# The whole prelu of three quads through ReLU and a VectorE pass, in place of dots on x

## The edit

Quads 5, 9 and 13 (the second quads of groups 1, 2 and 3) lose their dots on x. Their ReLU is taken with a scale and a bias by `size`, and then VectorE adds `slope` times the hidden values from the bank (`make_whole`, one instruction for each pair), so that the buffer holds the whole prelu but for its sign and the bias's linear part, which is in `row_const` already; `relu_dots` takes `whole_weights` for them. The bank of such a pair is given back to TensorE only when VectorE has read it. GpSimd makes the constants (`prepare_whole`). Beside that the order changes: the second spread of a group goes behind the dots on x of the group that follows, and the maximum of groups 1 and 2 is taken between the quadrants of VectorE's sums.

```diff
--- before.py
+++ after.py
@@ -46,6 +46,13 @@
 H_BANKS = 3
 EARLY_PAIRS = H_BANKS + 2
 W_HALF = TOKENS + 1
+WHOLE_QUADS = [5, 9, 13]
+WHOLE_PAIRS = [quad * 2 + i for quad in WHOLE_QUADS for i in range(2)]
+WHOLE_ROWS = [quad * QUAD + i for quad in WHOLE_QUADS for i in range(QUAD)]
 WARM_UPS = 10
 BIAS_BEHIND_PAIR = 2
 
@@ -101,6 +108,10 @@
         x_weights = sb("x_weights", [P, ROWS * USED + PLACES])
         relu_weights = sb("relu_weights", [P, PLACES * (USED + 1)])
         w2_lin = sb("w2_lin", [P, 1])
+        whole_weights = sb("whole_weights", [P, PLACES * (USED + 1)])
+        one_less_a, twice, sign = sb("one_less_a", [P, 1]), sb("twice", [P, 1]), sb("sign", [P, 1])
+        slope, size = sb("slope", [P, 1]), sb("size", [P, 1])
+        whole_bias = sb("whole_bias", [P, len(WHOLE_QUADS), QUAD])
         wx = sb("wx", [P, 2])
         wx_product = sb("wx_product", [P, 2, H])
         row_const = sb("row_const", [P, BLOCKS])
@@ -162,9 +173,9 @@
 
             return x_weights[:, row * USED:(row + 1) * USED]
 
-        def relu_dot_weights(place):
-
-            return relu_weights[:, place * USED:(place + 1) * USED]
+        def relu_dot_weights(weights, place):
+
+            return weights[:, place * USED:(place + 1) * USED]
 
         def slots_of(k):
             return slice(GROUP_START[k] - SPREAD_QUADS, GROUP_START[k] - SPREAD_QUADS + GROUP_QUADS[k])
@@ -193,6 +204,7 @@
         bias_summed, bias_ready, bias_placed = sem("bias_summed"), sem("bias_ready"), sem("bias_placed")
         wx_ready, x_weights_ready = sem("wx_ready"), sem("x_weights_ready")
         w2_scaled, w2_placed = sem("w2_scaled"), sem("w2_placed")
+        whole_step, whole_ready, made_whole = sem("whole_step"), sem("whole_ready"), sem("made_whole")
         const_summed, const_ready = sem("const_summed"), sem("const_ready")
         mask_scaled, mask_ready = sem("mask_scaled"), sem("mask_ready")
         w1a_copied, built, pool_scaled, pool_built = (
@@ -250,8 +262,29 @@
                                         of("w1a").unsqueeze(1).to_broadcast([P, QUAD, H]),
                                         ALU.add).then_inc(pool_built, 1)
 
+            def prepare_whole():
+                nc.gpsimd.tensor_scalar(one_less_a[:, :], of("a"), -1.0, 1.0, ALU.mult, ALU.add).then_inc(whole_step, 1)
+                nc.gpsimd.tensor_scalar(twice[:, :], of("a"), 1.0, 2.0, ALU.is_le, ALU.mult).then_inc(whole_step, 1)
+                pool.wait_ge(whole_step, 2)
+                nc.gpsimd.tensor_scalar(sign[:, :], twice[:, :], 1.0, -1.0, ALU.mult, ALU.add).then_inc(whole_step, 1)
+                pool.wait_ge(whole_step, 3)
+                nc.gpsimd.tensor_tensor(size[:, :], one_less_a[:, :], sign[:, :], ALU.mult).then_inc(whole_step, 1)
+                nc.gpsimd.tensor_tensor(slope[:, :], of("a"), sign[:, :], ALU.mult).then_inc(whole_step, 1)
+                own = whole_weights[:, :].rearrange("p (r s) -> p r s", s=USED + 1)[:, :, 0:USED:PLACES]
+                nc.gpsimd.tensor_tensor(own, of("w2").unsqueeze(2).to_broadcast([P, PLACES, PARTS]),
+                                        sign[:, :].unsqueeze(2).to_broadcast([P, PLACES, PARTS]), ALU.mult
+                                        ).then_inc(whole_step, 1)
+                pool.wait_ge(whole_step, 6)
+                pool.wait_ge(bias_ready, 1)
+                blocks = slice(WHOLE_QUADS[0] // PLACES, BLOCKS)
+                seconds = bias[:, :].rearrange("p (j r) -> p j r", r=BLOCK_ROWS)[:, blocks, QUAD:2 * QUAD]
+                nc.gpsimd.tensor_tensor(whole_bias[:, :, :], seconds,
+                                        size[:, :].unsqueeze(2).to_broadcast([P, len(WHOLE_QUADS), QUAD]), ALU.mult
+                                        ).then_inc(whole_ready, 1)
+
             nc.gpsimd.memset(x_weights[:, :], 0.0).then_inc(columns_zeroed, 1)
             nc.gpsimd.memset(relu_weights[:, :], 0.0).then_inc(columns_zeroed, 1)
+            nc.gpsimd.memset(whole_weights[:, :], 0.0).then_inc(columns_zeroed, 1)
             pool.wait_ge(first_loaded, 16)
             build_w(POOL_QUADS[0])
             pool.wait_ge(second_loaded, 16)
@@ -266,6 +299,7 @@
             build_w(POOL_QUADS[2])
             pool.wait_ge(mask_loaded, 16)
             mask_low_for(0)
+            prepare_whole()
             pool.wait_ge(const_ready, 1)
             mask_add_for(0)
             build_w(POOL_QUADS[3])
@@ -291,7 +325,14 @@
             def relus(quad):
                 for pair in range(quad * QUAD_PAIRS, (quad + 1) * QUAD_PAIRS):
                     act.wait_ge(h_ready, pair + 1)
+                    if pair == WHOLE_PAIRS[0]:
+                        act.wait_ge(whole_ready, 1)
                     for row in range(pair * PAIR, (pair + 1) * PAIR):
+                        if row in WHOLE_ROWS:
+                            at, i = divmod(WHOLE_ROWS.index(row), QUAD)
+                            done = nc.scalar.activation(relu[:, row, :], hidden_of(row), ACT.Relu,
+                                                        bias=whole_bias[:, at, i:i + 1], scale=size[:, :])
+                            continue
                         done = nc.scalar.activation(relu[:, row, :],
                                                     hidden_of(row), ACT.Relu,
                                                     bias=bias[:, row:row + 1])
@@ -360,6 +401,14 @@
                 block_cand = of("cand")[:, j * BLOCK_ROWS:(j + 1) * BLOCK_ROWS].rearrange("p (r g) -> p r g", g=QUAD)
                 nc.vector.tensor_scalar(own, block_cand.unsqueeze(3).to_broadcast([P, PLACES, QUAD, PARTS]),
                                         wx[:, 1:2], wx[:, 0:1], ALU.mult, ALU.add).then_inc(x_weights_ready, 1)
+
+            def make_whole(quad):
+                for pair in range(quad * QUAD_PAIRS, (quad + 1) * QUAD_PAIRS):
+                    rows = slice(pair * PAIR, (pair + 1) * PAIR)
+                    dve.wait_ge(relu_ready, pair + 1)
+                    nc.vector.scalar_tensor_tensor(
+                        relu[:, rows, :], hidden_bank(pair)[:, 0:PAIR * TOKENS].rearrange("p (r t) -> p r t", r=PAIR),
+                        slope[:, :], relu[:, rows, :], ALU.mult, ALU.add).then_inc(made_whole, 1)
 
             def mask_and_max(k):
                 dve.wait_ge(mask_ready, block_of(k) + 1)
@@ -448,15 +497,22 @@
             dve.wait_ge(const_summed, 1)
             nc.vector.tensor_scalar(row_const[:, :], const_ps, of("b2"), None, ALU.add).then_inc(const_ready, 1)
             build_w(12)
+            mask_and_max(0)
+            cut(0)
             for k in range(SPREAD_GROUPS):
-                mask_and_max(k)
-                cut(k)
+                make_whole(WHOLE_QUADS[k])
                 invert_totals(2 * k)
                 weighted_sums(2 * k)
                 if k == SPREAD_GROUPS - 1:
                     mask_and_max(k + 1)
-                invert_totals(2 * k + 1)
-                weighted_sums(2 * k + 1)
+                    invert_totals(2 * k + 1)
+                    weighted_sums(2 * k + 1)
+                else:
+                    invert_totals(2 * k + 1)
+                    weighted_sums(2 * k + 1, range(0, 2))
+                    mask_and_max(k + 1)
+                    weighted_sums(2 * k + 1, range(2, QUAD))
+                    cut(k + 1)
             copy_turned(3)
             mask_and_max(4)
             dve.wait_ge(weights_used, len(HALVES) * QUAD)
@@ -475,6 +531,8 @@
                 for pair in range(quad * QUAD_PAIRS, (quad + 1) * QUAD_PAIRS):
                     if quad in POOL_QUADS:
                         pe.wait_ge(pool_built, POOL_QUADS.index(quad) + 1)
+                    if pair - H_BANKS in WHOLE_PAIRS:
+                        pe.wait_ge(made_whole, WHOLE_PAIRS.index(pair - H_BANKS) + 1)
                     if pair >= EARLY_PAIRS + H_BANKS:
                         pe.wait_ge(relu_ready, pair - H_BANKS + 1)
                     elif pair >= EARLY_PAIRS:
@@ -520,7 +578,7 @@
                 pe.wait_ge(x_weights_ready, block_of(k) + 1)
                 if k == 0:
                     pe.wait_ge(bias_ready, 1)
-                elif quads.start == 0:
+                elif 0 in quads:
                     pe.wait_ge(max_ready, k)
                 for r in quads:
                     for g in range(QUAD):
@@ -536,8 +594,12 @@
                 last = GROUP_QUADS[k] - 1
                 for r in quads:
                     pe.wait_ge(relu_ready, (GROUP_START[k] + r + 1) * QUAD_PAIRS)
+                    weights = relu_weights
+                    if GROUP_START[k] + r in WHOLE_QUADS:
+                        pe.wait_ge(made_whole, (WHOLE_QUADS.index(GROUP_START[k] + r) + 1) * QUAD_PAIRS)
+                        weights = whole_weights
                     for g in range(QUAD):
-                        done = nc.tensor.matmul(scores(k, g), relu_dot_weights(place_of(k, r)),
```

(5 more changed lines are left out.)

## The computation

```python
B, T, D, H = 512, 200, 128, 128
cand_exp = broadcast_to(candidate[:, None, :], transformer_out.shape)
att_input = concatenate([transformer_out, cand_exp, transformer_out * cand_exp], axis=-1)
h = att_input @ W1 + b1
h = where(h >= 0, h, a * h)              # prelu, a = 0.25
scores = (h @ W2 + b2)[..., 0]
scores = where(mask, scores, -inf)
weights = softmax(scores, axis=-1)
y = einsum('bt,btd->bd', weights, transformer_out)
```

## Where the time went without the edit

| | before |
|---|---|
| time, median of 3 runs | 52.54 us (52.28 to 52.71) |
| the profiled execution's own time | 52.56 us |
| its span on the slowest core | 50.4 us |
| spans of the other cores | 49.9 to 50.4 us |
| TensorE busy | 45.0 us, 89% |
| VectorE busy | 31.0 us, 61% |
| ScalarE busy | 26.6 us, 53% |
| GpSimd busy | 27.5 us, 54% |
| chain that ended last, TensorE's share | 78% |
| mean granted TensorE clock | 0.985 to 1.000 of full speed |

### One profiled run, no edit

How to read it: one execution, slowest core, us unless ns; L and a number is a source line. 1 busy time by engine, 2 the same in 40 slices (tenths; PEclk the granted TensorE clock), 3 DMA queues, 4 the chain that set the end, 5 groups by cost and what they waited for, 6 DMA issues and landing times.

```text
span 50.4 us, 1496 instructions; the slowest of 8 cores (49.9 to 50.4 us)
## 1 busy us (share of the span) xinstructions
PE 45.0 (89%) x550; PEld 33.1 (66%) x550; DVE 31.0 (61%) x166; ACT 26.6 (53%) x78; POOL 27.5 (54%) x36
## 2 busy tenths in 40 slices
PE   2999619999999999999999999999999999999600
PEld 1335316859875996976679699566988657578300
DVE  3007909999994362967946099497436927975230
ACT  0381000399990499695019969800896903827200
POOL 5209809999439829999991899993069200000000
PEclk9999999999999999999999999999999999999999
DMA  0499799999999999999976888761000000000000
GB/s 0 81 283 132 167 313 293 288 312 319 282 388 355 310 338 345 294 382 315 302 189 183 235 204 224 214 159 54 0 0 0 0 0 0 13 0 8 12 5 2
DMA packets 2770, 8.83 MB, mean 175 GB/s; under 512 B 419, under 2 KB 1452, under 8 KB 2508
## 3 DMA queue, kind: packets, MB, share of 16 engines
q1 hardware_dynamic: 2474, 8.50, 57.3%
q10 hardware_dynamic: 290, 0.24, 2.1%
HBM read 8.71 MB, written 0.03 MB: 173 GB/s over the span
## 4 chain that ended last, share of the span: by engine, by line
PE 78%; DMA 12%; SPq 2%; DVE 1%; issue 1%
PE h_bank L488 41%; DMA x<-x_in 12%; PE s_bank L530 12%; PE s_bank L540 11%; PE w_banks L562 3%; PE w_banks L488 3%; SPq L218 2%; PE h_bank L593 2%; PE h_bank L575 2%; PE s_bank L593 1%; PE w_banks L593 1%; DVE y_turned L418 1%; PE w_banks L511 1%; DVE inv_turned L412 0%; DVE turned L407 0%
## 5 line engine op out<-in xcount | busy, mean ns | idle before, releaser
L488 PE MATMUL h_bank<-x,w_eff 128*128 128x200 f32 x120 | 23.1, 341 | 1.6 <-DMA x<-x_in 1.5
L488 PEld LDWEIGHTS h_bank<-x,w_eff 128*128 128x128 f32 x120 | 19.9, 190 | 4.2 <-issue 2.1
L295 ACT ACTIVATE relu<-h_bank,bias 128x200 f32<-128x200 f32 x60 | 20.4, 435 | 1.5 <-PE h_bank L488 1.4
L399 DVE CUSTOM_DVE_ANT_0 product<-w_banks,x 128x200 f32<-128x200 f32 x48 | 13.9, 355 | 0.0
L245 POOL TENSOR_TENSOR w_eff<-first 128x512 f32<-128x512 f32 x10 | 10.4, 1041 | 5.8 <-DVE parts L380 3.7
L249 POOL TENSOR_TENSOR w_eff<-w_eff,first 128x512 f32<-128x512 f32 x10 | 12.7, 1273 | 0.8
L353 DVE SCALAR_TENSOR_TENSOR w_eff<-first,w_banks 128x128 f32<-128x128 f32 x24 | 6.6, 337 | 2.7 <-ACT w_banks L326 2.7
L530 PE MATMUL s_bank<-x,x_weights 128*12 128x200 f32 x128 | 6.6, 334 | 0.0
L540 PE MATMUL s_bank<-relu,relu_weights 128*12 128x200 f32 x128 | 6.4, 333 | 0.0
L308 ACT ACTIVATE exps<-neg_score,neg_max 128x200 f32<-128x200 f32 x3 | 1.4, 463 | 7.7 <-DVE neg_max L369 7.7
L540 PEld LDWEIGHTS s_bank<-relu,relu_weights 128*12 128x12 f32 x128 | 3.6, 93 | 1.6
(11 more groups left out here) (49 smaller groups left out, 28.5 us busy)
## 6 DMA issues: line engine op xcount, KB each, us to landing
x<-x_in SPq DMA_DIRECT2D x2, 1600.0 KB, 17.4
x_tok<-x_tok_in SPq DMA_DIRECT2D x2, 884.0 KB
x<-x_in SPq DMA_DIRECT2D x4, 400.0 KB, 8.2
x<-x_in SPq DMA_DIRECT2D x1, 800.0 KB, 10.5
x<-x_in SPq DMA_DIRECT2D x3, 200.0 KB, 6.2
x<-x_in SPq DMA_DIRECT2D x2, 100.0 KB, 2.7
first<-first_in ACTq DMA_DIRECT2D x1, 160.0 KB, 2.9
mask<-mask_in SPq DMA_DIRECT2D x1, 100.0 KB, 8.0
```

The costliest lines, as they stand in the source:

```text
L295: done = nc.scalar.activation(relu[:, row, :], hidden_of(row), ACT.Relu, bias=bias[:, row:row + 1])
L399: done = nc.vector.tensor_tensor_reduce(product[:, r * QUAD + g, :], places[:, r, g, 0:TOKENS], x[:, row, :], scale=1.0, scalar=0.0, op0=A ...
L488: done = nc.tensor.matmul(hidden_of(row), w_eff[:, row, :], x[:, row, :], start=True, stop=True)
```

## On the chip

Slower: a run takes 1.4% more time than it did.

| | before | after |
|---|---|---|
| time, median | 52.52 us (52.28 to 52.71, 4 runs) | 53.16 us (53.05 to 53.3, 4 runs) |
| ratio, 95% interval | | 1.014 (1.010 to 1.018) |
| the profiled execution's own time | 52.56 us | 53.13 us |
| its span on the slowest core | 50.4 us | 50.6 us |
| time above the longest span, median | 2.12 us (41 runs, with those beside the experiments; 2.16 in the profiled one) | 2.49 us (4 runs) |

The kernel became 1.4% slower; 1.4% faster was forecast. The span grew by less than the time did: part of the loss lies outside what the trace of the instructions covers.

The account below looks back on a forecast made before the run. TensorE's products were taken to bound the kernel from 8.4 to 46.9 us. Dots worth 1.1 us leave them, but VectorE's tail lets only about 0.75 us through: 52.54 - 0.75 = 51.8 us, range 51.4 to 52.5 us.

Parts of the forecast that it names:

- the ReLU of the second quad ends near 20.1 us, about 0.8 us behind the products: ScalarE, pair's ReLU before VectorE's pass: end at 17.49 + 2.65 us; sums over tokens then begin near 20.9 us, not 19.95.
- The passes' length: VectorE: six added passes over 128x400 numbers, estimated at 0.6 us each, 3.6 us in all.
- the way to be slower: Passes take 0.9 us or more; spreads and h_bank waits stall TensorE over 0.5 us in every group: 53.1 us.
- the spread has moved: it fits: TensorE's spread, now behind the dots on x at about 23.6 us, finds VectorE's sums over tokens ended near 23.2 us.
- The 1.1 us off TensorE: Dots on x of quads 5, 9 and 13 leave TensorE's chain, about 0.37 us a quad: 3 x 0.37 = 1.1 us.
- GpSimd's seven instructions: GpSimd: seven small instructions of 0.2 to 0.3 us each fall mostly into its 1.51 us wait before mask_add.
- the copy of "turned" 0.75 us earlier: VectorE's copy before TensorE's last big sums comes at 43.9 us, before at 44.64: about 0.75 us earlier instead of 1.1.

## Looking back

### Why the prediction was wrong

The forecast was 0.75 us less; the kernel took 0.64 us more, 53.16 us instead of 52.52. The main cause is that ScalarE's twelve ReLUs with a scale from a column took 530 ns instead of 432 with a number, so that VectorE's passes gave the banks back too late for TensorE: 0.93 us.

**What the measured 0.64 us are.** Two parts of 0.37 us each, together 0.74 us, which lies within the interval of the measured ratio (1.010 to 1.018, about 0.5 to 0.9 us). In the loop, from the fifth quad's products to the last sums, TensorE's chain took 31.03 us instead of 30.66. Above the span the time stood at 2.49 us instead of 2.12.

| term of the loop | how it was measured | us |
|---|---|---|
| order of spreads and maxima | the kernel before with the order alone: 30.90 | +0.24 |
| three quads of dots on x less | the changed kernel without the passes: 29.89 | -1.01 |
| VectorE's passes | the passes put back, the ReLU's scale a number: 30.10 | +0.21 |
| the ReLU's scale read from a column | the changed kernel: 31.03 | +0.93 |

**The main cause is the ReLU's second operand column.** The prediction took the twelve ReLUs as unchanged. With bias and scale both from columns each took 530 ns; with 0.75 as a number 432 ns. They overlap (four of 530 ns, 2.12 us, lie in 1.74 us), so four in a row end 0.33 us later (1.74 against 1.41 us). VectorE was idle and waiting for each pass, so the passes came late, and with them the banks: TensorE's 16 products took 3.17 and 3.21 us instead of 2.90, eight took 1.70 instead of 1.55, and the stretch of dots and last spread was 0.19 us longer (2.56 against 2.37). That is 0.27 + 0.31 + 0.15 + 0.19 = 0.92 us, the 0.93 measured by changing only that operand. The column is worth 98 ns a ReLU.

**The long ReLU and the pass cost only together.** Without the passes, the same long ReLUs held nothing back (2.90 us for each 16 products). The bank now comes back behind ReLU and pass in series, and there little slack is left. TensorE takes a new bank every 0.67 us in this stretch (16 loads of weights in 2.67 us). With the short ReLU the second pass ended at 20.63 us (19.34 + 1.29) and TensorE wanted that bank at about 20.74 (19.40 + 2 x 0.67), 0.11 us later. The long ReLUs take 0.33 us.

**The step "the ReLU of the second quad ends near 20.1 us, about 0.8 us behind the products" failed.** It used 2.65 us for eight ReLUs of the old form. Counted from the start of the fifth quad's products they ended 4.0 us behind it instead of 3.7. The prediction also never set the passes' ends against the moment at which TensorE wants the bank back; it looked only at the sums over tokens.

**The passes' length was right, and partly by luck.** They took 0.634 us; 0.6 was estimated. But the two rows given for it, 0.28 us for 128 columns and 0.43 us for 201, make about 0.84 us for 400 by a straight line, so the 0.6 did not come out of them. The prediction named stalls for h_bank as the way to be slower, with 53.1 us, and tied them to passes of 0.9 us and to over 0.5 us of stall in every group. That 53.1 us lies beside the measured 53.16 is chance: the passes were short, the waits for banks cost 0.27, 0.31 and 0.15 us, and 0.37 us of the loss lie above the span.

**The step "the spread has moved: it fits" was half right.** The sums were done in time in groups 1 and 2. But the prediction gave the move no price, and it cost 0.24 us. A run of 32 dots took 1.48 us where it followed the hidden layer's products or a spread, and 1.35 us where it followed other dots. The spread, put between the dots on x and those on the ReLU, makes two runs of one, and the dots on the ReLU took 1.47 to 1.49 us instead of 1.35 in each of two groups. A change of data type is not needed for it: the dots behind the fp32 hidden products took 1.48 us too. The profile lists the spreads with `12*128` weights, the hidden products with `128*128` and the dots with `128*12`, so each of the 1.48 us runs follows products of another shape; that the shape is what costs the 0.12 us was not shown.

**The 1.1 us off TensorE were nearly right:** 1.01 us. A quad was priced at a quarter of 1.48 us, which counts in the 0.12 us that the first dots of a run cost and that stay; 1.48 - 1.14 is 0.34 us a quad.

**GpSimd's seven instructions fell into its wait, as forecast.** They took 0.19 to 0.23 us each, and with them alone the loop took 30.64 us, as before.

**The end.** The prediction put the copy of "turned" 0.75 us earlier than before and let VectorE's tail hold back 0.35 of the 1.1 us. Counted from the fifth quad's products, the copy came 0.37 us later than before (28.54 against 28.17 us, core 7). That VectorE's tail would hold back part of the gain was right, but at another place: with the short ReLU 0.21 us of the passes' cost remain, and they lie at the last spread, which waits for a bank that VectorE's sums still read (its last five loads of weights start at 41.05 us on core 4, released by `weighted`, VectorE's sums).

**What was not in the sum at all: 0.37 us above the span.** The prediction carried the difference of time and span over unchanged. Six VectorE instructions that only set unused columns, together with GpSimd's constants, unused too, raised it from 2.12 to 2.51 us; the constants alone (2.17), the six instructions alone (2.14) and these with TensorE's waits (2.16) did not. So the passes' work, their columns and the waits are not needed for it. What it is in the two programs together that does it, and what takes the time behind the span, stays open. It also accounts for 0.44 us in the kernel with numbers for scale and slope: 0.62 us faster in the loop, it measured 52.32 us against 52.46, ratio 0.998 (0.994 to 1.002).

### What to carry to other kernels

Before work is inserted between a producer and the release of a buffer, write down when the buffer is wanted back, and price each changed operand of the producer, not only the new instruction: a column in place of a number was worth 0.10 us an instruction and 0.93 us in all. Moving other instructions between two runs of like ones can have a price of its own, here 0.12 us each time a spread stood between the dots. Where a gain of half a per cent matters, compare the spans and the time above them apart: twelve unused instructions moved the latter by 0.33 us down, and six with unused constants by 0.39 us up.

### What the runs showed of the hardware

The time above the span took three levels over eleven kernels: 1.79 us (twelve VectorE instructions more), 2.11 to 2.17, and 2.49 to 2.58. The kernel before kept its level in three rounds, with cores at granted clocks from 0.85 to 1.0. The two upper levels do not differ in the third instruction fetch on queue q14: on core 4 it came 1.6 us behind the span's end both with six unused VectorE instructions (2.14 us above the span) and in the changed kernel (2.49 us), and the kernel before has none (2.12 us). At the lowest level it came 4 us before the span's end; that is one kernel, and whether the two belong together is not shown. No run shows what makes the steps.

A column operand cost ScalarE 98 ns (530 against 432) and VectorE 58 ns (634 against 576) in these forms.
